# Issuing the first casting weight loads before the first inverse roots, and moving half of a layer's absolute sums two blocks on

### Which function is being tuned?

```python
xn = layernorm(x)
k, v, r = xn @ Wk.T, xn @ Wv.T, sigmoid(xn @ Wr.T)
state[t] = decay * state[t-1] + k[t]*v[t];  wkv[t] = state[t-1] + eu * k[t]*v[t]
s = (r * wkv) @ Wo.T
h = silu(xn @ wg.T) * (xn @ wu.T)          # wg, wu, wd: int32 / 127
x = x + s * silu(h @ wd.T)
xn = layernorm(x)                          # layer 1
s = trajectories(xn, guidance)             # windows of 8 differences, softmax over 512 guides
scale = max(mean(abs(weight)), 1e-5)       # weight: 1024 x 1024
wt = clip(round(weight / scale), -1, 1)
x = x + s * silu(xn @ (wt * scale).T)
```

### What does the change do?

The first four casting loads have no wait of their own before; they stand behind the inverse roots in GpSimd's program. Now the first two wait for the first tile of tokens and stand ahead of the first pair's roots, and the other two stand ahead of the second pair's roots. VectorE takes the statistics of all four tiles before it scales the first. The absolute sums of layer 1's tiles 4 to 7 go from blocks 17 to 20 to blocks 19 to 22, their addition from block 21 to 22, and the matmul and the scale from block 22 to 23.

```diff
 # pool
-        for p in range(2):
-            ln0_rstd(0, p)
-            first_cast(2 * p)
-            first_cast(2 * p + 1)
+        e.wait_ge(xin[0][0], 16)
+        first_cast(0)
+        first_cast(1)
+        ln0_rstd(0, 0)
+        first_cast(2)
+        first_cast(3)
+        ln0_rstd(0, 1)
 # pe, ug
-                    elif hb == 22:
+                    elif hb == 23:
 # dve, prep
-            elif hb == 21:
+            elif hb == 22:
                 e.wait_ge(q["abs_a"], 8)
...
-            elif hb == 22:
+            elif hb == 23:
                 e.wait_ge(q["tot_mm"], 1)
...
 # dve
-        for j in range(3):
+        for j in range(NT):
             ln0_stats(0, j)
-        ln0_apply(0, 0)
-        ln0_stats(0, 3)
-        for j in range(1, NT):
+        for j in range(NT):
             ln0_apply(0, j)
 # act, prep
-            elif 10 <= hb < 14 or 17 <= hb < 21:
-                k = hb - 10 if hb < 14 else hb - 13
+            elif 10 <= hb < 14 or 19 <= hb < 23:
+                k = hb - 10 if hb < 14 else hb - 15
```

### Where does the old version spend its time?

The page is one execution under the profiler, slowest core; times in us unless marked ns, Lnnn a source line. Parts: engine busy times, 40 slices in busy tenths (PEclk is TensorE's granted clock), DMA queues, the critical chain, the costliest instruction groups (busy, mean ns, idle before and its releaser), DMA issues.

```text
span 1834.0 us, 25587 instructions; the slowest of 8 cores (1824.7 to 1834.0 us)
## 1 busy us (share of the span) xinstructions
PE 1772.4 (97%) x8894; PEld 826.3 (45%) x8894; DVE 726.2 (40%) x1247; ACT 521.5 (28%) x775; POOL 256.7 (14%) x541
## 2 busy tenths in 40 slices
PE   5998999999999999999999999999999999999975
PEld 2443454444444444444444444444444444444432
DVE  2363635434253433433444333443335343352133
ACT  2332233222423223322332223322242322322122
POOL 1101121112110121111210102011100011010022
PEclk9999999999999999999999999999999999999988
DMA  8999889887887867667556664334343443434301
GB/s 153 206 199 197 160 139 201 186 169 165 165 192 171 178 168 191 167 158 194 171 171 175 170 194 157 136 138 162 131 156 126 156 164 123 142 117 138 127 1 46
DMA packets 48220, 287.16 MB, mean 157 GB/s; under 512 B 5728, under 2 KB 6112, under 8 KB 25056
## 3 DMA queue, kind: packets, MB, share of 16 engines
q1 hardware_dynamic: 33840, 190.08, 31.1%
q0 software_dynamic: 14112, 95.43, 30.9%
q10 hardware_dynamic: 144, 0.03, 0.0%
HBM read 336.90 MB, written 44.04 MB: 208 GB/s over the span
## 4 chain that ended last, share of the span: by engine, by line
PE 94%; DMA 3%; POOL 1%; issue 1%; DVE 1%; ACT 0%; POOLq 0%; DVEq 0%; SPq 0%; ACTq 0%
PE ps L573 34%; PE ps L526 18%; PE ps L635 18%; PE ps L620 6%; PE ps L463 6%; PE ps L500 3%; PE ps L444 3%; PE ps L390 2%; DMA ring<-w_gu 1%; DMA tg<-wlT 1%; PE ps L495 1%; PE ps L491 1%; DMA xa<-x 0%; PE ps L473 0%; PE ps L476 0%
## 5 line engine op out<-in xcount | busy, mean ns | idle before, releaser
L573 PE MATMUL ps<-xn0T,ring 128*128 128x512 bf16 x3072 | 687.3, 380 | 10.0 <-ACT sgt L1052 5.0
L573 PEld LDWEIGHTS ps<-xn0T,ring 128*128 128x128 bf16 x3072 | 299.2, 98 | 368.9 <-issue 18.0
L526 PE MATMUL ps<-xn0T,ring 128*128 128x512 bf16 x1536 | 340.3, 381 | 1.4 <-ACT xn0T L941 1.4
L635 PE MATMUL ps<-ring,h 128*128 128x512 bf16 x1536 | 336.4, 379 | 0.0
L838 DVE TENSOR_TENSOR h<-ps,sgt 128x512 bf16<-128x512 f32 x192 | 132.6, 691 | 484.9 <-PE ps L573 388.2
L1052 ACT ACTIVATE sgt<-ps 128x512 bf16<-128x512 f32 x192 | 114.7, 598 | 460.4 <-PE ps L573 459.3
L526 PEld LDWEIGHTS ps<-xn0T,ring 128*128 128x128 bf16 x1536 | 149.7, 98 | 178.2 <-issue 5.6
L635 PEld LDWEIGHTS ps<-ring,h 128*128 128x128 bf16 x1536 | 149.4, 98 | 176.3
L463 PE MATMUL ps<-wl_tern,xn1T 128*128 128x512 bf16 x512 | 117.3, 383 | 0.0
L620 PE MATMUL ps<-ring,trs 128*128 128x512 bf16 x512 | 113.1, 379 | 0.0
L712 DVE TENSOR_TENSOR kvs<-ps,kc 128x512 bf16<-128x512 f32 x64 | 44.1, 690 | 149.9 <-PE ps L526 149.6
(11 more groups left out here) (136 smaller groups left out, 1269.2 us busy)
## 6 DMA issues: line engine op xcount, KB each, us to landing
ring<-b_gu SPq DMA_DIRECT2D x54, 1024.0 KB, 5.3
ring<-w_gu POOLq DMA_DIRECT2D x42, 1024.0 KB, 13.8
ring<-b_kvr SPq DMA_DIRECT2D x36, 768.0 KB, 4.5
ring<-w_d POOLq DMA_DIRECT2D x24, 1024.0 KB, 10.9
ring<-b_d SPq DMA_DIRECT2D x24, 1024.0 KB, 5.1
ring<-w_kvr POOLq DMA_DIRECT2D x28, 768.0 KB, 9.0
out<-tg SPq DMA_DIRECT2D x32, 512.0 KB, 7.0
b_gu<-ring SPq DMA_DIRECT2D x12, 1024.0 KB, 9.8
```

What stands on the lines that cost most here:

```text
L526: m = e.matmul(ps[:, KVR_BANKS[n % 6], :], wv[:, k, i, :], xn0T[:, i, :], start=(i == 0), stop=(i == DB - 1))
L573: m = e.matmul(ps[:, (2 * hb + k) % 4, :], wv[:, hb % 2, k, i, :], xn0T[:, i, :], start=(i == 0), stop=(i == DB - 1))
L635: m = e.matmul(ps[:, j, :], h_sb[:, 8 * v + b, j * 128:(j + 1) * 128], wv[:, b, :], start=(v == 0 and b == 0), stop=(v == 2 and b == 7))
```

### How fast was the old version?

| what | value |
|---|---|
| median of 3 runs | 2100.38 us |
| lowest and highest of the 3 | 1850.04 and 2127.97 us |
| the profiled execution's own time | 1836.03 us |
| span of its slowest core in the profile (core 5) | 1834.0 us |
| TensorE (PE) busy | 1772.4 us, 97% of the span |
| VectorE (DVE) busy | 726.2 us, 40% |
| ScalarE (ACT) busy | 521.5 us, 28% |
| GpSimd (POOL) busy | 256.7 us, 14% |

### Did it help?

The edit hardly moved the run time (-0.34%).

The changed kernel takes 1830.45 us, the median of 21 runs, against 1836.54 us before, also over 21 runs. The ratio is 0.9966, 95% interval 0.9957 to 0.9976, so the change is worth 6.1 us, a third of a per cent. In some executions of either kernel one die is granted a lower clock for long and the time is up to 2190.62 us; two of the three runs that gave 2100.38 us were such, and while a median here is over all runs, every ratio leaves such executions out and every table such cores.

What follows compares the result with a forecast made beforehand. TensorE, busy for 97% of the span, was taken to bound the kernel; savings of 4 + 1 + 2 = 7 us, set against 1836 us profiled and 1850 us timed, gave about 1840 us, range 1826 to 2122 us.

Steps and rivals of the forecast that it cites:

- The whole wait goes: First chunk, gate and up: TensorE's wait of 5.0 us for ScalarE's absolute sums would vanish with the sums two blocks later.
- The 7 us: Two blocks of gate and up: 32 matmuls take about 7 us, so the tile will have landed by block 19.
- the 380 ns: Time per matmul, taken from the profile page, from which the two blocks' length of about 7 us was said to follow.
- 5.0 us, of which 1 us comes back: First chunk: the 5.0 us wait goes, some may return as waits for the ring, so 4 us were counted saved.
- 1 us from an earlier first matmul: Lead-in: loads start some 6 us earlier, second roots about 1 us earlier, so the first matmul gains about 1 us.
- 1.33 us of issuing loads: Lead-in: the second inverse roots were said to wait behind 1.33 us of issuing, delaying the second pair's scaling.
- 2 us from the ring's head start: First chunk: earlier casting loads may take 2 us off six waits, 4.9 us in all, for gate and up weights.
- The range: Whole kernel: 1826 to 2122 us, made wide to hold the spread of the kernel's own three times, 1850 to 2128 us.
- The 1840 us: Whole kernel: the predicted time, from the profiled 1836 us and the lowest timed run's 1850 us with 7 us saved.

### Why was the prediction right, and where its sum was not?

**The main cause.** Before, ScalarE stood at block 17 waiting for the last tiles of layer 1's weight to land, and TensorE stalled behind it, 5.8 us on the mean of the cores (5.0 to 6.4 us). With only the absolute sums moved two blocks on, the kernel took 1831.82 us against 1836.86 us: 5.0 of the 6.1 us of the full change. With only the start changed it took 1836.74 us, no gain.

**"The whole wait goes": right.** The prediction held that the move by two blocks, some 7 us of matmuls, gives the tile the time to land, and that TensorE's wait of 5.0 us goes. Seven cores of the changed kernel do not wait for the sums at all, the eighth for 0.9 us. ScalarE itself still waits for the tile, as its timeline on core 5 shows, but now TensorE has two more blocks to work on. Before, then after:

```profile
144.69 1.06 ACT L1072 ACTIVATE g<-xn1T 128x1024 bf16<-128x1024 f32 x1 [12.50 <-DMA tg<-wlT]
```

```profile
140.18 1.06 ACT L1073 ACTIVATE g<-xn1T 128x1024 bf16<-128x1024 f32 x1 [6.43 <-DMA tg<-wlT]
```

The 7 us are right, but they do not come out of the 380 ns that the prediction takes: 32 times 380 ns is 12.2 us. 380 ns is the time of one matmul from its start to its end, and successive ones overlap; in the chain of waits 32 of them take 6.91 us, 216 ns each.

**"5.0 us, of which 1 us comes back": the net was near, its two parts were not.** The prediction counted 4 us for the move of the sums, which alone measured 5.0 us. That it came so near is in part luck: the stall cost more than its length, more came back, and the two errors nearly cancel.

The part that I left out is the clock. Behind a stall of 5 to 6 us the granted clock was 0.50 on all eight cores, and in the changed kernel it stayed at 1.00 there. 0.50 is the 1.2 GHz level of the two. The same 64 matmuls took 16.83 us after the idle stretch and 13.97 us when matmuls that nobody reads had filled it: 2.86 us on that core. On the mean of the cores, gate and up without TensorE's idle time took 87.7 us before (97.27 less 9.55) and 85.7 us after (91.01 less 5.34), 2.0 us less for the same matmuls. The Trainium skill, TensorE: Matmul & The Clock Gate, Part 1, says that half speed is the default and that activity releases it; the trace agrees, with 0.50 behind the idle stretch and 1.00 elsewhere in this phase.

The return was larger as well. Of the stall's 5.8 us, 0.1 us is left on the mean of the cores; but short waits in gate and up grew by 1.5 us, and the projections, which had next to none (0.3 us), have 2.1 us. Most of them end when a casting load lands, since TensorE asks for each unit earlier while the transfer engines are full (share 0.99 to 1.04 from 140 to 160 us on core 5). The Trainium skill, Trainium Kernel Development and Optimization, Key Constraints, says that transfers issued from SyncE, ScalarE and GpSimd share the same 16 engines; that fits waits that move instead of going, with 0.99 to 1.04 as the share.

Not all of them are waits for the ring. On seven of the eight cores one wait in the projections, of 0.4 to 1.3 us, is for ScalarE; behind it stands VectorE, which now waits 6.1 to 6.9 us for the last tile of the next chunk's tokens, where before it waited at most 2.3 us. On core 5 of the changed kernel:

```profile
171.93 0.69 DVE L660 BATCH_NORM_STATS2 bst<-xb 128x6 f32<-128x512 f32 x1 [6.23 <-DMA xb<-x]
...
185.50 0.60 ACT L991 ACTIVATE g<-ps 128x512 bf16<-128x512 f32 x1 [3.87 <-DVE t L682]
...
189.56 3.61 PE L623 MATMUL ps<-ring,trs 128*128 128x512 bf16 x16 [1.27 <-ACT kvs L997]
```

When the second four sums read tiles already at hand and waited for no load, the time was 1832.88 us, not below the 1831.82 us of the sums moved alone. So no wait for the sums is left to win, and what is left points to the loads; that they set the limit is not shown by a run of its own.

**"1 us from an earlier first matmul": the shift was there, the gain was not, alone.** The prediction read the second inverse roots as held up by 1.33 us of issuing loads. On all eight cores of before they waited 0.96 or 0.97 us after that issuing, for VectorE's statistics of the fourth tile; so it is VectorE's new order that lets them start earlier, and the 1 us came out for another reason than the one given. With the start changed alone the first matmul came 1.1 us earlier on the mean of six cores (21.55 against 22.63 us) and gate and up began 0.7 us earlier, but the wait for the sums ends when a tile lands, and it landed no earlier: the first sum behind that wait began at 144.03 us against 142.67 us. The wrong step was to count a gain upstream of a stall that a load ends. Together with the moved sums it may be worth about 1 us (6.1 against 5.0 us), but the intervals of the two ratios, 0.9957 to 0.9976 and 0.9963 to 0.9985, overlap, so this stays open.

**"2 us from the ring's head start": wrong.** The prediction took 2 us off the waits for gate-and-up loads because the first casting loads start earlier. These waits were 4.3 us on the mean of the cores before and 4.8 us after. The head start was gone by then: a ring of four buffers is full once four units have landed. Between 28 and 32 us the transfer engines' share is 0.56 to 0.87 on the eight cores of the changed kernel and 1.01 to 1.07 on those of before. The loads that start earlier then wait for buffers.

**The range.** 1826 to 2122 us held the time, but its upper part answered no effect of this change; it came from three runs of before that lay between 1850 and 2128 us. With the 21 runs of before, whose median is 1836.54 us, a range of 1826 to 1850 us would have done. The 1840 us itself is 9.5 us above the 1830.45 us measured, and above the 1836.54 us of before, because it starts between the profiled 1836 us and a timed run of 1850 us; 1836 us less the 7 us is 1829 us. So the forecast was right as a difference, 7 us against 6.1 us, and only by its wide range as a level.

### What carries over to other kernels?

Before counting a gain, look at what ends the next wait downstream: if it is a transfer, work that comes earlier only waits longer, as here with the earlier start. A short idle stretch of TensorE can cost more than its length: here a wait of 5.8 us cost 2.0 us more by the clock. So moving the consumer of a late load a few blocks on can be worth more than the wait that the profile lists; but where the transfers run full, expect them to take part of it back, here over 3 us.

### What did the runs show of the hardware?

Adding to the kernel before 24 matmuls that nobody reads, in TensorE's wait for the sums, made it 0.9 us faster (ratio 0.9990, 0.9981 to 0.9999), by keeping TensorE busy where it would have idled: on six of eight cores the granted clock then never fell in the first chunk, where before it had fallen to 0.50 on all eight. On the two other cores, with 2.1 and 2.2 us of waiting left behind the filling, it still fell; one core with 2.4 us left did not, so the length of the rest alone does not tell which. With the sums waiting for no load, it fell on one core behind a wait of 2.55 us in the projections.

The small load of ones that stands behind the token tiles was also slowed by the earlier casting loads: it took 6.4 to 7.7 us to landing on all cores of the two kernels with the old start (before, sums moved alone) and 7.7 to 27.9 us on those of the two with the new one. ScalarE's preparation waited for it, on core 0 of after until 33.91 us, and no wait of TensorE lies behind that.
